# Differential attention: AV for two key blocks at a time, with four blocks of exponentials kept

## The diff under test

AV runs twice a unit, for two key blocks each, behind the third score of blocks 2 and 0, where before it ran four times, for one block each. The exponentials of all four blocks have their own room: two in `e_mem`, two in columns 7,168 to 11,264 of `W13`. That overwrites expert weights there, and they are loaded again (2 MB) after the attention's output projection. The waits are counted anew.

```diff
-        E = [e_mem[:, 2048 * r:2048 * r + 2048].rearrange("p (m t) -> p m t", m=MU) for r in range(2)]
+        E = [mem.rearrange("p (m t) -> p m t", m=MU) for mem in
+             (e_mem[:, 0:2048], e_mem[:, 2048:4096], W13[:, SCRATCH:SCRATCH + 2048], W13[:, SCRATCH + 2048:SCRATCH + 4096])]
...
             sp.dma_start(SW13, d["sw13"]).then_inc(S["sw13_in"], 16)
+            sp.dma_start(W13[:, SCRATCH:SCRATCH + 4096], d["w13"][:, SCRATCH:SCRATCH + 4096]).then_inc(S["w13_in"], 16)
             store_tiles(1)
...
-                pe.wait_ge(S["w13_in"], 64 + 16 * n)
+                pe.wait_ge(S["w13_in"], 64 + 32 * n)
...
-                def av(u, b, j):
-                    pe.wait_ge(S["u1_exp"], 16 * u + 4 * j + 4)
-                    for m in range(MU):
-                        last = mm(PS[32 * m:32 * m + 32, 6, :], VA[:, b, j, m // 2, :], E[j % 2][:, m, :],
-                                  start=(j == 0), stop=(j == TB - 1), skip_group_check=True)
+                def av(u, b, half):
+                    pe.wait_ge(S["u1_exp"], 16 * u + 8 * half + 8)
+                    for j in (2 * half, 2 * half + 1):
+                        for m in range(MU):
+                            last = mm(PS[32 * m:32 * m + 32, 6, :], VA[:, b, j, m // 2, :], E[j][:, m, :],
+                                      start=(j == 0), stop=(j == TB - 1), skip_group_check=True)
                     last.then_inc(S["u1_av"], 1)
...
-                            if m == 2 and j:
-                                if j == 1 and not (first and u4 == 0):
+                            if m == 2 and j == 2:
+                                if not (first and u4 == 0):
 
                                     pe.wait_ge(S["u1_os"], u)
-                                av(u, u4 % 2, j - 1)
-                            elif m == 2 and not (first and u4 == 0):
-                                av(u - 1, (u4 + 1) % 2, 3)
+                                av(u, u4 % 2, 0)
+                            elif m == 2 and j == 0 and not (first and u4 == 0):
+                                av(u - 1, (u4 + 1) % 2, 1)
...
-                av(15, 1, 3)
+                av(15, 1, 1)
...
-                    act.wait_ge(S["u1_av"], 4 * u + 4)
+                    act.wait_ge(S["u1_av"], 2 * u + 2)
...
-                        if not (first and u4 == 0 and j < 2):
-
-                            act.wait_ge(S["u1_av"], 4 * u + j - 1)
+                        if not (first and u4 == 0):
+
+                            act.wait_ge(S["u1_av"], 2 * u - 1 + j // 2)
                         for m in range(MU):
                             act.wait_ge(S["u1_scores"], 16 * u + 4 * j + m + 1)
-                            act_fn(E[j % 2][:, m, :], PS[:, RING[16 * u4 + 4 * j + m], :], ACT.Exp, scale=SCALE1)\
+                            act_fn(E[j][:, m, :], PS[:, RING[16 * u4 + 4 * j + m], :], ACT.Exp, scale=SCALE1)\
...
-                        pool.wait_ge(S["u1_av"], 4 * u - 4)
+                        pool.wait_ge(S["u1_av"], 2 * u - 2)
```

## The program it belongs to

```python
p1 = softmax(einsum('bthd,bshd->bhts', q1, k1) * hd ** -0.5)   # 16 heads, hd = 8, t = s = 512
p2 = softmax(einsum('bthd,bshd->bhts', q2, k2) * hd ** -0.5)
attn1 = einsum('bhts,bshe->bthe', p1, v)                       # e = 16
attn2 = einsum('bhts,bshe->bthe', p2, v)
attn = attn1 - lambda_full * attn2
attn = attn * rsqrt(mean(attn * attn, -1) + eps) * subln_weight * (1 - LAMBDA_INIT)
x = x + attn.reshape(B, T, 256) @ Wo.T
```

## The kernel as it stood

| what | value |
|---|---|
| median of 3 runs | 1027.63 us (1023.09 to 1028.23) |
| profiled execution, time / span | 1022.81 us / 1021.0 us |
| PE busy | 808.3 us (79%), 3969 matmuls |
| DVE busy | 511.7 us (50%) |
| ACT busy | 433.4 us (42%) |
| AV matmuls (L752) | x512, 68.2 us busy |
| row maxima (L1132, DVE) | x256, 160.3 us busy |
| exponentials (L1423, ACT) | x256, 138.4 us busy |
| DVE's reciprocal L1157 in two units in a row | starts at 642.52 and 655.34 us |

### Its profile

How to read it: one execution, slowest core, us unless ns; L and a number is a source line. 1 busy time by engine, 2 the same in 40 slices (tenths; PEclk the granted TensorE clock), 3 DMA queues, 4 the chain that set the end, 5 groups by cost and what they waited for, 6 DMA issues and landing times.

```text
span 1021.0 us, 14360 instructions
## 1 busy us (share of the span) xinstructions
PE 808.3 (79%) x3969; PEld 482.4 (47%) x3976; DVE 511.7 (50%) x1265; ACT 433.4 (42%) x888; POOL 386.8 (38%) x428
## 2 busy tenths in 40 slices
PE   6763667867639999990889999999578729999991
PEld 4431223555427777770343333332165517777771
DVE  4696787572113333223378888886753103332321
ACT  2256576132104444440527777777532103444440
POOL 0154000007735666668301111110006735666663
PEclk9885799868959999995879999999877959999996
DMA  8914869403346777769965221110003445777766
GB/s 270 323 55 116 197 132 364 200 1 128 140 127 127 153 146 148 145 112 125 125 143 189 43 44 43 42 42 2 1 29 110 147 139 110 146 147 147 151 122 154
DMA packets 106919, 129.81 MB, mean 127 GB/s; under 512 B 19128, under 2 KB 96632, under 8 KB 105976
## 3 DMA queue, kind: packets, MB, share of 16 engines
q1 hardware_dynamic: 83832, 98.24, 35.1%
q0 software_dynamic: 23040, 31.00, 18.8%
HBM read 72.79 MB, written 56.21 MB: 126 GB/s over the span
## 4 chain that ended last, share of the span: by engine, by line
PE 51%; DVE 15%; issue 11%; POOL 10%; DMA 8%; SPq 2%; ACT 2%; POOLq 1%; DVEq 0%; ACTq 0%
PE PS L652 12%; PE PS L677 8%; POOL xbuf L1514 8%; PE PS L777 5%; PE PS L752 5%; PE PS L736 4%; PE PS L430 3%; DMA y0b<-stack_mem,meta_i 3%; DVE nm L1132 2%; PE PS L640 2%; PE PS L454 2%; PE PS L664 2%; PE PS L479 1%; DMA stack_mem<-parts 1%; PE PS L715 1%
## 5 line engine op out<-in xcount | busy, mean ns | idle before, releaser
L652 PE MATMUL PS<-W,stack_mem 128*128 (+1 forms) x512 | 177.3, 470 | 3.5 <-DVE stack_mem L1083 3.5
L1132 DVE TENSOR_REDUCE nm<-PS 128x1 f32<-128x512 f32 x256 | 160.3, 683 | 29.2 <-PE PS L736 29.0
L1423 ACT ACTIVATE e_mem<-PS 128x512 f32<-128x512 f32 x256 | 138.4, 596 | 45.8 <-PE PS L777 44.7
L1514 POOL DMA_INDIRECT xbuf<-stack_mem,idx x96 | 94.5, 984 | 157.2 <-issue 99.4
L1100 DVE TENSOR_TENSOR e_mem<-e_mem,PS 128x176 f32<-128x176 f32 x128 | 43.2, 338 | 220.3 <-ACT e_mem L1376 188.7
L677 PE MATMUL PS<-stack_mem,e_mem 88*128 88x256 f32 x512 | 121.3, 379 | 2.1 <-ACT e_mem L1356 2.1
L652 PEld LDWEIGHTS PS<-W,stack_mem 128*128 128x128 f32 x512 | 94.2, 194 | 37.3 <-DVE stack_mem L1083 4.7
L1366 ACT ACTIVATE stack_mem<-PS,meta_w 128x256 f32<-128x256 f32 x128 | 53.8, 471 | 117.5 <-PE PS L677 117.5
L736 PE MATMUL PS<-stack_mem 96*128 96x512 bf16 x256 | 99.3, 395 | 5.3 <-DMA stack_mem<-parts 3.3
L677 PEld LDWEIGHTS PS<-stack_mem,e_mem 88*128 88x128 f32 x512 | 92.2, 190 | 13.1 <-ACT e_mem L1356 2.6
L777 PE MATMUL PS<-stack_mem 99*128 99x512 bf16 x256 | 95.8, 383 | 2.3 <-POOL VA L1557 1.0
(11 more groups left out here) (188 smaller groups left out, 1253.5 us busy)
## 6 DMA issues: line engine op xcount, KB each, us to landing
stack_mem<-xbuf SPq DMA_DIRECT2D x64, 289.0 KB, 3.8
stack_mem<-w_dram SPq DMA_DIRECT2D x64, 176.0 KB
xbuf<-empty SPq DMA_DIRECT2D x2, 4624.0 KB, 26.6
parts<-W SPq DMA_DIRECT2D x64, 128.0 KB
W<-w_dram SPq DMA_DIRECT2D x3, 2560.0 KB, 24.0
W<-w_dram SPq DMA_DIRECT2D x2, 3584.0 KB, 11.6
stack_mem<-parts SPq DMA_DIRECT2D x32, 192.0 KB
stack_mem<-parts SPq DMA_DIRECT2D x64, 96.0 KB
```

The costliest lines, as they stand in the source:

```text
L652: last = mm(PS[:, 2 + 2 * (k % 2) + s, 0:2 * INTER], XBT[k % 2][:, c, s * P:(s + 1) * P], W13[:, bass.ds(e * (C * 2 * INTER) + c * 2 * INT ...
L1132: v.tensor_reduce(nm[:, slot % 2, x // MU, x % MU:x % MU + 1], PS[:, 3 + RING[16 * slot + x], :], AX_X, ALU.max, negate=True).then_inc(S[" ...
L1423: act_fn(E[j % 2][:, m, :], PS[:, RING[16 * u4 + 4 * j + m], :], ACT.Exp, scale=SCALE1)\
L1514: p.indirect_dma_start(xbuf, bass.IndirectOffsetOnAxis(ap=idx[:, t, k:k + 1], axis=0), SRC[:, t, :], None, bounds_check=SLOTS - 1, oob_is_ ...
```

## Forecast, written ahead of the run

In the second attention, TensorE, all but full, and VectorE were taken to hold each other up through a ring of three PSUM banks. Sum: 1027.6 + 5 (units) + 1 (end) = 1033 us, 8 in 10 between 1025 and 1040.

## Timing with the edit

Slower: a run takes 1.3% more time than it did.

The kernel became slower: 1039.26 us (4 runs, 1038.71 to 1040.69) against 1025.40 us for the kernel before on the same chip. The ratio is 1.0129, with a 95% interval of 1.0095 to 1.0164. The forecast was 1033 us, with 1025 to 1040 as the range. The direction and the place were right, but the change was expected to cost about 6 us and cost 13.9; the measured time lies only 0.7 us inside the upper end of the range.

The account below looks back on a forecast made before the run.

Parts of the forecast that it names:

- The change takes no instruction away: Second attention: no instructions are removed; four bursts of AV are only joined into two.
- A joined burst spans about 2.4 us: TensorE, between the row-score matmuls either side of a burst: estimated 2.4 us joined, against 1.54 us for a single one.
- 1.3 us in one place and 0.4 to 0.5 us in another: TensorE in a unit: two joined bursts save about 1.3 us of gaps; if TensorE alone paces, a unit shortens 0.4 to 0.5.
- The unit goes from 12.8 to 13.15 us: Second attention: VectorE idling and TensorE waiting for a bank add 0.35 us in each of some 14 units, 5 us.
- the model: Following VectorE's ring of three PSUM banks, at most 1.83 us of work, bank by bank: about 13.15 us a unit.
- A gap of 1.54 us is nearly covered: VectorE behind a single burst: its three banks, 1.83 us of work, nearly cover the gap and the 0.42 us after issue.
- The end loses about 1 us: Last two units, at ScalarE's pace: an early joined burst delays the rows of unit 14 by about 1 us; VectorE's squares follow.
- The reload is hidden: The 2 MB reload falls where DMA is nearly idle and should be hidden.
- The other side, 1021 us if TensorE alone sets the pace: Second attention: queue never dry, units 0.4 to 0.5 us shorter, kernel 1021 us; faster by over 0.5% was given 0.12.
- main term: Second attention: 0.35 us more in each of some 14 units, 5 us in the sum.

## Looking back

### Why the direction was right and the size was not

**The main cause.** TensorE writes row scores into a ring of three PSUM banks, and VectorE takes their maxima at 0.61 us each. With AV joined into bursts of two key blocks, the distance between the row scores on the two sides of a burst grew from 1.54 to 2.40 us, while three banks hold 1.83 us of work. VectorE ran dry behind both bursts of a unit, for 1.1 to 1.5 us each, and behind its row work (the normalising of the finished sums, once a unit) TensorE waited in turn for banks. VectorE's idle time before its maxima grew from 1.55 to 2.53 us a unit. A unit, read as the distance between the reciprocals of that row work, went from 12.60 to 13.50 us, 10.8 us over the twelve middle units, and the end behind them lost 2.3 us. With four single bursts put back, and everything else of the change left in, the unit was 12.60 us again and the kernel's ratio to the one before was 1.000 (0.9973 to 1.0028). With maxima over half the columns in both kernels (one execution each), the joined one took 12.31 us a unit and the single one 12.36 us. With ScalarE's exponentials halved in the joined one (one execution), the units stayed as long as they were, except for one in a dip of TensorE's granted clock. So the loss comes through VectorE's ring, and neither from the burst on TensorE itself nor through ScalarE's ring.

**"The change takes no instruction away": right.** TensorE's busy time went from 808.3 to 809.9 us.

**A joined burst spans about 2.4 us: right.** It was 2.40 us, so two of them save TensorE 2 x (2 x 1.10 - 1.96) = 0.48 us a unit, when each gap is counted less the pair of scores that it would take anyway (1.54 - 0.44 and 2.40 - 0.44). The prediction said 1.3 us in one place and 0.4 to 0.5 us in another. The first is the difference of the raw gaps, 4 x 1.54 - 2 x 2.4, and leaves out that the pairs of scores in the two gaps that vanish are still to be issued, 0.44 us each. The second is right. Even with VectorE's maxima halved only 0.05 us of it arrived; about 0.4 us was lost again between TensorE's scores, and whether to ScalarE's ring or to VectorE's was not separated.

**The unit goes from 12.8 to 13.15 us: the step that was mis-sized.** The mechanism was right, but the term was 0.35 us and measured 0.90. Two things were wrong with it, the base by 0.22 us and the unit after by 0.35 us. The base was one unit, read from two reciprocals 12.82 us apart. In the kernel before, the reciprocals are 12.45, 12.45, 12.82 and 12.77 us apart, over and over (12.66 in the first and the last of the twelve), with a mean of 12.60:

```profile
617.63 0.25 DVE L1157 RECIPROCAL rec<-PS 128x16 f32<-128x16 f32 x1
...
630.08 0.25 DVE L1157 RECIPROCAL rec<-PS 128x16 f32<-128x16 f32 x1
...
642.52 0.25 DVE L1157 RECIPROCAL rec<-PS 128x16 f32<-128x16 f32 x1
...
655.34 0.25 DVE L1157 RECIPROCAL rec<-PS 128x16 f32<-128x16 f32 x1
...
668.11 0.25 DVE L1157 RECIPROCAL rec<-PS 128x16 f32<-128x16 f32 x1
```

I compared a model of a short unit with a measured long one. And the model, in which VectorE has three full banks when a burst begins, holds for only half of the units. After the change the short ones take 13.19 to 13.33 us, near the 13.15, the long ones 13.74 to 13.80, and the first and the last of the twelve 13.63:

```profile
635.48 0.25 DVE L1160 RECIPROCAL rec<-PS 128x16 f32<-128x16 f32 x1
...
648.81 0.25 DVE L1160 RECIPROCAL rec<-PS 128x16 f32<-128x16 f32 x1
...
662.59 0.25 DVE L1160 RECIPROCAL rec<-PS 128x16 f32<-128x16 f32 x1
...
676.33 0.25 DVE L1160 RECIPROCAL rec<-PS 128x16 f32<-128x16 f32 x1
...
689.63 0.25 DVE L1160 RECIPROCAL rec<-PS 128x16 f32<-128x16 f32 x1
```

By the code, the sequence of banks (each unit starting at bank 0, 1, 2, 1 of its ring) comes back to a bank after two scores in place of three at two of the four changes of unit. The trace of the kernel after shows it: in the long unit from 648.81 to 662.59 the two row scores at the change start 1.20 us apart, and in the short one from 676.33 to 689.63 they start 0.60 us apart:

```profile
650.71 0.39 PE L738 MATMUL PS<-stack_mem 96*128 96x512 bf16 x1 [0.58 <-DVE nm L1135]
...
651.91 0.39 PE L738 MATMUL PS<-stack_mem 96*128 96x512 bf16 x1 [0.52 <-DVE nm L1135]
...
678.19 0.39 PE L738 MATMUL PS<-stack_mem 96*128 96x512 bf16 x1 [0.54 <-DVE nm L1135]
...
678.79 0.39 PE L738 MATMUL PS<-stack_mem 96*128 96x512 bf16 x1
```

So TensorE reaches the joined burst of a long unit with less queued for VectorE. At 652.95, the last row score ahead of that burst, VectorE had 1.3 us of maxima left (its series from 649.97 lasts until 654.24), where three banks are 1.8, and it then idled for 1.52 us in place of 1.08. A ring without this repeat was not run. With half maxima the long units of the kernel before fall from 12.82 to 12.28 us and the short ones stay at 12.45, so before the change VectorE cost only the long ones time, 0.24 us in the mean; after it, 1.19 us in all. "A gap of 1.54 us is nearly covered" was therefore too kind as well: VectorE idled for 0.3 to 0.7 us behind three of the four single bursts of a unit.

**The end loses about 1 us: mis-sized too, at 2.3 us.** In the last two units ScalarE's exponentials set the pace: with them halved in the joined kernel the end shrank from 30.7 to 27.8 us. Four bursts instead of two put it back to 28.4 us. The three distances of the end went from 10.25, 10.05 and 8.10 us to 11.14, 11.43 and 8.10: two of them grow, by 0.9 and 1.4 us, where the sum had counted one delay of 1 us. ScalarE sits idle behind the joined bursts there, as in this piece of the timeline of the kernel after:

```profile
730.67 1.92 PE L755 MATMUL PS<-W,VA 128*32 128x512 f32 x16
...
732.52 0.82 PE L780 MATMUL PS<-stack_mem 99*128 99x512 bf16 x3
...
732.95 0.60 ACT L1426 ACTIVATE e_mem<-PS 128x512 f32<-128x512 f32 x1 [1.17 <-PE PS L780]
```

**The reload is hidden: right.** The 2 MB of expert weights landed 8.5 us after their issue, in a stretch with little other DMA, and the same reload with four single bursts left the kernel's time where it was.

**The other side, 1021 us if TensorE alone sets the pace: did not come about.** It needed a queue that never runs dry, and VectorE's ran dry behind both bursts of every unit.

**Luck in the total.** The 1033 us hold a main term of less than half its measured size, 5 us against 10.8, and the end at less than half. The kernel before also came out 2.2 us faster in its median of four than the 1027.6 that the sum started from. That the measured time still lies inside the range owes as much to the range's width as to the sum.

A deeper ring would be the thing to try, but the kernel has no bank left: three for the scores, three for the row scores, one for AV and one for the transposes. The Trainium skill, page "PSUM — Partial Sum Buffer", section "Specifications (TRN2)", gives eight banks of 2 KiB, 512 FP32 values, a partition. The kernel's own allocation, eight banks of 512, agrees with it. Such a ring was not tried.

### What to carry to other kernels

When one engine feeds others through a short ring, add the time from issue to the consumer's start to the feeder's longest gap, and compare the sum with the work that the consumer has left when the gap begins. Here that was 1.54 + 0.42 = 1.96 us with single bursts and 2.40 + 0.42 = 2.82 us with joined ones, against 1.83 us in three full banks, and less where the ring was not full. What is missing is idle time of the consumer at each burst, and it costs time where neither engine has slack to make it up: here merging bursts lost 0.90 us a unit to save at most 0.48. And take the base of such a sum over the whole period of the pattern, here four units, not from one unit.

### What was not expected of the hardware

Half the columns did not halve ScalarE's time: three exponentials in a row over 256 columns kept it busy for 1.12 us (0.37 each), over 512 columns for 1.52 us (0.51 each). VectorE's maxima came closer to half, four in 1.41 us (0.35 each) against four in 2.48 (0.62 each).

Back-to-back score matmuls of 512 bf16 columns started 0.22 us apart at a granted clock of 1.00, as at 656.20, 656.42 and 656.64 us in the kernel after. The Trainium skill, page "TensorE: Matmul & The Clock Gate", section "Wait — 56ns, not 53.3ns?", states 215.7 ns for this at 2.4 GHz; the trace agrees as far as its 0.22 us goes.

The second attention was otherwise repeatable to hundredths of a microsecond: the kernel with four bursts and the one before have the same mean unit, 12.60 us, in executions of two sets of runs. The rest of the kernel, with its dips of the granted clock (0.50 against 0.69 over the same stretch behind the load of the shared weights), was not. That is why the units and not the totals carry the conclusions here.
